# Recurrent attention with gated experts on eight cores: Wo's column means inside K's fold, VectorE's Wo work ahead of Q's bias rows

**Profile.** How to read it: one execution, slowest core, us unless ns; L and a number is a source line. 1 busy time by engine, 2 the same in 40 slices (tenths; PEclk the granted TensorE clock), 3 DMA queues, 4 the chain that set the end, 5 groups by cost and what they waited for, 6 DMA issues and landing times.

```text
span 1003.4 us, 17773 instructions; the slowest of 8 cores (956.2 to 1003.4 us)
## 1 busy us (share of the span) xinstructions
PE 871.4 (87%) x5871; PEld 538.3 (54%) x5871; DVE 790.1 (79%) x1090; ACT 520.4 (52%) x897; POOL 367.1 (37%) x348
## 2 busy tenths in 40 slices
PE   5986996779999899978999978898999988999974
PEld 1223443646666566645656654555665655666631
DVE  6943327568999879987999987777998997999983
ACT  0000331656666556655676655555675756666630
POOL 2454001012444434443435442433444443534311
PEclk9997997899999899999999998998999999999987
DMA  9999995936999999999999999999999999999851
GB/s 269 326 198 274 169 219 88 163 63 106 189 183 175 173 201 194 167 188 209 178 185 188 191 166 192 184 184 189 189 185 188 186 188 194 188 170 175 149 115 43
DMA packets 36602, 180.10 MB, mean 179 GB/s; under 512 B 7456, under 2 KB 7584, under 8 KB 22048
## 3 DMA queue, kind: packets, MB, share of 16 engines
q0 software_dynamic: 31184, 161.51, 87.6%
q1 hardware_dynamic: 5328, 17.46, 5.6%
HBM read 327.83 MB, written 16.78 MB: 343 GB/s over the span
## 4 chain that ended last, share of the span: by engine, by line
DVE 29%; DMA 25%; issue 22%; PE 14%; ACT 6%; DVEq 1%; POOL 1%; ACTq 0%; SPq 0%; POOLq 0%
DMA xb<-x,idx 21%; DVE work L1019 6%; DVE work L977 6%; DVE work L962 5%; ACT work L698 5%; DMA out<-yb,idx 4%; DVE work L985 3%; PE E_ps L454 3%; PE O_ps L454 3%; DVE retT L999 2%; PE K_ps L468 2%; PE Q_ps L468 2%; PE V_ps L468 1%; DVE wo_sb L924 1%; DVE gb L856 1%
## 5 line engine op out<-in xcount | busy, mean ns | idle before, releaser
L608 PE MATMUL E_ps<-ew,xnT 128*128 128x512 bf16 x1024 | 246.0, 392 | 41.2 <-DMA ew<-ew,idx 40.4
L692 ACT ACTIVATE work<-work 128x1024 f32<-128x1024 f32 x64 | 67.7, 1057 | 241.3 <-DVE work L1019 241.3
L608 PEld LDWEIGHTS E_ps<-ew,xnT 128*128 128x128 bf16 x1024 | 101.2, 100 | 160.1 <-issue 61.7
L346 POOL DMA_INDIRECT ew<-ew,idx x64 | 90.4, 1412 | 176.1 <-PE E_ps L608 119.5
L977 DVE TENSOR_TENSOR_SCAN work<-mask,work 128x1024 f32<-128x1024 bf16 x64 | 146.7, 2292 | 4.6
L360 POOL DMA_INDIRECT out<-yb,idx x64 | 72.1, 1127 | 183.1 <-DVE yb L1049 165.9
L587 PE MATMUL K_ps<-xnT,wck_sb 128*128 128x256 bf16 x1024 | 134.3, 289 | 1.3 <-ACT work L665 1.3
L545 PE MATMUL O_ps<-wo_sb,retT 128*128 128x512 bf16 x512 | 123.5, 385 | 10.4 <-DVE yb L1037 10.2
L587 PE MATMUL Q_ps<-xnT,wcq_sb 128*128 128x256 bf16 x1024 | 126.5, 278 | 0.0
L587 PE MATMUL V_ps<-xnT,wv_sb 128*128 128x256 bf16 x1024 | 123.7, 275 | 0.0
L673 ACT ACTIVATE work<-work,psc 128x256 f32<-128x256 f32 x256 | 116.1, 500 | 12.1 <-ACT work L665 0.4
(11 more groups left out here) (173 smaller groups left out, 1050.7 us busy)
## 6 DMA issues: line engine op xcount, KB each, us to landing
xb<-x SPq DMA_DIRECT2D x16, 512.0 KB, 14.8
wv_sb<-x SPq DMA_DIRECT2D x8, 512.0 KB, 14.4
wo_sb<-x SPq DMA_DIRECT2D x8, 512.0 KB, 15.1
ew<-wo POOLq DMA_DIRECT2D x6, 512.0 KB, 24.8
ew<-wkp POOLq DMA_DIRECT2D x2, 1024.0 KB, 13.3
wcq_sb<-wk POOLq DMA_DIRECT2D x4, 512.0 KB, 18.7
ew<-wqp POOLq DMA_DIRECT2D x2, 1024.0 KB, 21.4
work<-wq POOLq DMA_DIRECT2D x4, 512.0 KB, 30.9
```

The costliest lines, as they stand in the source:

```text
L346: g.indirect_dma_start(out=ew[hub_slot(hc)][:], out_offset=None, in_=ew_h, in_offset=IndirectOffsetOnAxis(idx_of(hc % 2, hc // 2), 0), ele ...
L608: i = t.matmul(E_ps[:, :], xnT_of(hc // 4, j, h), ew[q][:, j * 512:(j + 1) * 512], start=(q < 4 and j == 0), stop=(q >= 4 and j == NJ - 1))
```

**Timings so far.**

- time before, median of 3 runs: 1004.49 us (1002.99 to 1032.34)
- profiled execution's own time: 1005.08 us
- its span, slowest core (core 6): 1003.4 us
- spans of the eight cores: 956.2 to 1003.4 us
- busy: PE, DVE, ACT, POOL: 871.4, 790.1, 520.4, 367.1 us

**Task.**

```python
xn = ln(x)
key, value, query = xn @ Wk.T + bk, xn @ Wv.T + bv, xn @ Wq.T + bq
kp = tanh(key @ Wkp.T + bkp) * phase_scale
qp = tanh(query @ Wqp.T + bqp) * phase_scale
mr, mi = cumsum over 64 rows of value*cos(kp), value*sin(kp)
ret = (mr*cos(qp) + mi*sin(qp)) / sqrt(1024)
s = xn + ln(ret, g, b) @ Wo.T + bo
# per block of 128 rows: sign bits of mean(xn) @ hyperplanes pick experts e1, e2
gate = silu(0.5 * (xn @ ew[e1] + xn @ ew[e2]))
out = x + s * gate
```

**Change tried.** The two ones-matmuls for Wo's column means move from the head of Q's fold into K's fold, after its block 13. On VectorE, two halves of the first tile (`xn_half(0)`, `xn_half(1)`), the second sum of Wo and the centring now come right after the first sum; Q's bias rows and the other three halves follow them.

```diff
@@ fold() of the tensor program
                     i.then_inc(p_fold, 1)
+                    if w == 0 and m == 13:
+
+                        t.wait_ge(v_accg, 1)
+                        for half, bank in ((0, E_ps), (1, O_ps)):
+                            t.matmul(bank[:, :], ones_f, yb[:, half * 512:half * 512 + 512],
+                                     start=True, stop=True).then_inc(p_cm, 1)
@@ the tensor program
             bias_rows(1, wqp_sb)
-
-            t.wait_ge(v_accg, 1)
-            for half, bank in ((0, E_ps), (1, O_ps)):
-                t.matmul(bank[:, :], ones_f, yb[:, half * 512:half * 512 + 512],
-                         start=True, stop=True).then_inc(p_cm, 1)
             fold(1, wqp_sb, wq_sb, d_wq)
@@ the vector program
             wo_acc(yb[:, 0:D], C_G, v_accg)
-            bias_row_out(1)
-            for G in range(5):
-                xn_half(G)
+            xn_half(0)
+            xn_half(1)
             wo_acc(gb[:], C_B, v_accb)
             wo_centred()
+            bias_row_out(1)
+            for G in range(2, 5):
+                xn_half(G)
             bias_col_out(1)
             out_bias()
```

**Estimate beforehand.** VectorE was taken to bound the kernel where the change acts. The removed 9.46 us stall, faster matmuls behind it and a shorter first K product make about 12 us: 1004.5 less 12 is 992.5 us, range 986 to 1001.

**Outcome.** Run time went down by 1.2%.

| | before | after |
|---|---|---|
| median of 8 runs each | 1006.06 us | 993.79 us |
| ratio of the comparable runs, 95% interval | 1 | 0.9881 (0.9861 to 0.9900) |
| span of the profiled execution, core 6 | 1003.4 us | 989.9 us |
| spans of the eight cores | 956.2 to 1003.4 us | 941.6 to 989.9 us |
| first tanh of step 0, core 6 | 175.40 us | 162.66 us |

The kernel became 1.2% faster by the ratio, about 12 us (10 to 14 us by its interval). Two of the eight runs before, at 1032 and 1038 us, were in a slower state of the chip; they lift that median, the ratio leaves them out, and the other six have a median of 1004.77 us. All eight cores have shorter spans, by 9.4 to 15.4 us. The last two rows of the table locate the gain: it is all there when the main loop begins.

A forecast was written before the change was run, and what follows sets the result against it.

The forecast's parts named there:

- The stall of 9.46 us goes: Between Q's bias columns and the bias matmuls: TensorE's 9.46 us standstill, waiting for VectorE's last centred tile of Wo, disappears.
- The matmuls behind the stall and the first K product get faster by about 2.5 us: Behind the stall, without low clock: first matmul 2.05 to about 1.1 us, second as much, first K product 0.7 us shorter.
- Wo is centred near 132 us, over 25 us before it is needed: VectorE, before Q's fold ends: mean matmuls in K's fold at 118 to 120 us let the centring end near 132 us.
- Q's bias rows and the other three halves follow at 133 to 135 us: VectorE after the centring: bias rows and other halves at 133 to 135 us, ahead of transposes needing them near 137 us.
- The hub gathers leave 12 us earlier, so the stretch filled with transfers begins with the same lead: GpSimd's first hub gathers: about 12 us earlier into idle DMA engines, so 300 to 600 us starts with that lead.
- The way to no gain: From 300 us on: transfers set the pace, early gathers stretch each other, time near 1003 or 1006 us; no own chance given.

**Why the prediction was right.**

The forecast was 992.5 us, 12 us less than before, within 986 to 1001. The changed kernel has a median of 993.79 us. Against the kernel before its ratio is 0.9881 (0.9861 to 0.9900), a gain of 1.2% or about 12 us.

The main cause is VectorE's order. Before the change VectorE did the second sum and the centring of Wo (some 22 us) only after it had waited 15.1 us for Q's bias rows and 18.1 us for the transposes that the third to fifth half of the first tile need. So TensorE, done with both folds, waited 9.46 us for it, on all eight cores. Doing that work ahead of these waits removes TensorE's wait. VectorE's new order alone, with the matmuls of the column means left where they were, took 989.09 us against 1001.92 us, ratio 0.9877; the matmuls' new place alone took 1001.27 us, ratio 1.0002.

Point by point:

- *The stall of 9.46 us goes.* It did, on all eight cores. On the slowest one the stretch from the bias columns' start to the first bias matmul fell from 11.40 to 1.87 us, by 9.53 us. With a stall of 11.13 us put back by extra VectorE work, the kernel took 1004.92 us and the gain was gone.
- *The matmuls behind the stall and the first K product get faster by about 2.5 us, because the clock no longer falls.* Measured 2.49 us: from the first bias matmul to the first tanh 6.32 us before, 3.83 us after, 6.30 us with the stall put back. The granted clock in the stall and just behind it was 0.50 (1.2 GHz) before and 1.00 (2.4 GHz) in the same place after. The Trainium skill, page "TensorE: Matmul & The Clock Gate", section "What's actually happening", says that the throttled clock is the default, that recent activity releases it, and gives 1.2 and 2.4 GHz as its two states; the trace agrees for this place, with 0.50 in the idle stretch and 1.00 where the work is unbroken. This term is a fifth of the whole gain and is easily missed when one counts only the idle time.
- *Wo is centred near 132 us, over 25 us before it is needed.* It was 130.4 us, 28 us ahead. The prediction let this rest on the matmuls of the column means being inside K's fold; that was not needed. With the matmuls at the old place the centring ended at 137.1 us, still 21 us ahead.
- *Q's bias rows and the other three halves follow at 133 to 135 us.* The bias rows were copied at 130.3 us, but the three halves ran at 136.6, 138.1 and 145.2 us, as each waits for TensorE's transposes in Q's fold (5.02, 0.94 and 6.58 us). The forecast overlooked these waits, which stood in the kernel before too; nothing came of it, as the work on Wo already lay ahead of them.
- *The hub gathers leave 12 us earlier, so the stretch filled with transfers begins with the same lead.* They left 12.0 us earlier, but for the first five gathers the step from there to the lead was not needed. With these five held back to 173.2 us, later than in the kernel before, the kernel took 990.63 us, ratio 0.9897: the lead stayed. They have slack, as the experts' products come three steps later. The gathers behind them wait for those products, so they left early in that run too (the sixth at 201.4 us, against 200.5 us in the changed kernel and 212.1 us before). That the full stretch begins early is thus right, but as a consequence of TensorE's lead, not of the first gathers.
- *The way to no gain: transfers set the pace from 300 us on and take the lead back.* It did not happen. The DMA engines are 1.02 busy from 300 to 600 us before and after, and waits for gathered experts and rows total some 81 us before and 88 us after in the slowest core (73 to 87 us in the four runs of the experiments), but the first tanh of step 63 is still 11.8 us early, after 12.7 us at step 0. How much the cores slow each other's transfers is shown by no run here, as all of them ran on eight cores. The stretch from the first tanh to the end is 828.0 us before and 827.2 us after.

That spans in single traces differ by a little more than 12 us (13.5 us in the slowest core) is spread: on one core the bias columns began up to 3.6 us apart between traces, whatever VectorE's order, and the jumps inside the loop are of a few us.

What stays open is why a stretch in which the DMA engines show a share of 1.0 did not swallow the lead. That five gathers began 15 us later than in the changed kernel could be made good ahead of it: from 200 to 300 us the share is 0.75 before, 0.84 after and 0.90 with late gathers. The full stretch itself was not tested: no run held its gathers back, and the ones that open it follow TensorE. It was not tested either how much of VectorE's work has to move: the second sum and the centring moved together.

**What to carry to other kernels.**

Look for the engine that makes another wait at the end of a stage, and then for its own idle time earlier in that stage: a wait in program order for something not yet needed (here a copy of bias rows that is used 30 us later, then halves of a tile that wait for transposes) can hold back long work that was ready. Price such a stall as its idle time plus the slow clock behind it (here 9.53 and 2.49 us). When two engines' starts move together, hold one of them back alone: it tells which one carries the gain, as far as the hold reaches. Read from the trace what releases the later issues: here only five gathers could be held alone, and the sixth followed the other engine.

**What the runs showed of the hardware.**

A DMA share near 1.0 over a stretch is not proof that earlier transfers would pay. Ten us in which the DMA engines moved almost nothing (shares 0.01 and 0.00 from 162 to 172 us) cost no time that could be measured, though the DMA share from 300 to 600 us was 1.02. Transfers that began 9 us earlier while TensorE was held were worth 2 us at the most.

TensorE's granted clock is not always at one of its two levels of 0.50 and 1.00. With VectorE's order alone changed it was 0.81 on the slowest core from 103 to 107 us, inside K's fold with no idle time, and eight matmuls of the fold took 2.27 us where they take 1.89 us at 1.00. In the other three runs of the experiments it was 0.81 there from 105 to 109 us, and in the kernels before and after it was 1.00. An estimate from these figures: 4 us at 0.81 in place of 1.00 delay what follows by some 0.8 us, which is part of the spread in when the bias columns begin.
